# A step's blocks of fields made by one GpSimd product instead of eight ScalarE copies

**Profiler page.** One profiled execution on the slowest core, in us unless ns is written; L12 is line 12 of the kernel. 1 busy time (PEld: TensorE's weight loads), 2 busy tenths in 40 slices (PEclk: granted clock), 3 DMA queues, 4 the chain that ended last, 5 costly groups with the idle time before them and its releaser, 6 DMA issues.

```text
span 706.7 us, 10397 instructions
## 1 busy us (share of the span) xinstructions
PE 681.2 (96%) x2773; PEld 499.6 (71%) x2773; DVE 577.3 (82%) x1976; ACT 350.1 (50%) x1055; POOL 424.1 (60%) x396
## 2 busy tenths in 40 slices
PE   3789999999999999999999999999999999999998
PEld 3756677777777776777777776777777777778583
DVE  6467999989999998989893598989999999999400
ACT  2164454565546464756361263755555555546303
POOL 6437878645888788458886278535445454545400
PEclk9999999999999999999999999999999999999999
DMA  5814330002331210013330120003330202000000
GB/s 144 296 29 104 102 103 17 3 1 71 107 103 44 62 50 4 1 32 104 102 88 4 29 80 5 0 2 100 101 96 19 85 21 79 1 0 1 0 1 0
DMA packets 29536, 38.73 MB, mean 55 GB/s; under 512 B 9774, under 2 KB 15043, under 8 KB 29222
## 3 DMA queue, kind: packets, MB, share of 16 engines
q1 hardware_dynamic: 23742, 36.14, 16.7%
q0 software_dynamic: 4352, 1.12, 2.1%
q10 hardware_dynamic: 1384, 0.82, 0.4%
HBM read 10.09 MB, written 0.00 MB: 14 GB/s over the span
## 4 chain that ended last, share of the span: by engine, by line
PE 83%; DVE 11%; DMA 3%; issue 1%; SPq 1%; ACT 1%; ACTq 0%
PE y_ps L431 18%; PE y_ps L433 18%; PE y_ps L432 17%; PE acc L413 14%; DVE prod L719 7%; PE z_ps L447 5%; PE g_ps L440 4%; PE y_ps L553 2%; DMA g_sum<-in_L_rec_W 1%; DMA rep<-in_tbl 1%; DVE x_tail L693 1%; DVE z L697 1%; SPq L289 1%; DVE w_tail L659 1%; PE y_ps L494 1%
## 5 line engine op out<-in xcount | busy, mean ns | idle before, releaser
L719 DVE SCALAR_TENSOR_TENSOR prod<-y_ps,x_p,prod 128x128 f32<-128x128 f32 x1600 | 435.8, 341 | 48.4 <-PE y_ps L433 46.2
L854 ACT ACTIVATE prod<-y_ps,x_p 128x128 f32<-128x128 f32 x768 | 219.6, 369 | 274.7 <-PE y_ps L433 272.6
L431 PE MATMUL y_ps<-w_head,x_head 128*128 128x512 f32 (+1 forms) x640 | 306.8, 479 | 4.2 <-DVE prod L719 4.1
L433 PE MATMUL y_ps<-w_head,x_tail 128*128 128x512 f32 (+1 forms) x640 | 249.6, 390 | 0.0
L432 PE MATMUL y_ps<-w_tail,x_head 128*128 128x512 f32 (+1 forms) x640 | 249.1, 389 | 0.0
L345 POOL TENSOR_TENSOR prod<-prod 128x896 f32<-128x896 f32 x64 | 135.7, 2120 | 172.2 <-DVE prod L719 171.5
L335 POOL DMA_INDIRECT emb<-in_tbl,idx x136 | 140.7, 1035 | 55.5 <-issue 29.8
L431 PEld LDWEIGHTS y_ps<-w_head,x_head 128*128 128x128 f32 x640 | 120.3, 188 | 60.3 <-DVE prod L719 20.1
L432 PEld LDWEIGHTS y_ps<-w_tail,x_head 128*128 128x128 f32 x640 | 120.6, 188 | 45.8 <-issue 23.6
L433 PEld LDWEIGHTS y_ps<-w_head,x_tail 128*128 128x128 f32 x640 | 120.2, 188 | 26.1
L413 PE MATMUL acc<-z_ring,w_tiles 117*128 117x512 f32 (+1 forms) x224 | 114.4, 594 | 1.5 <-DVE z_ring L681 1.5
(11 more groups left out here) (93 smaller groups left out, 290.7 us busy)
## 6 DMA issues: line engine op xcount, KB each, us to landing
rep<-x_sb SPq DMA_DIRECT2D x350, 78.0 KB
g_sum<-in_L_rec_W SPq DMA_DIRECT2D x2, 2496.0 KB, 12.4
emb<-in_tbl,idx POOLq DMA_INDIRECT x136, 2.7
rep<-in_W_top SPq DMA_DIRECT2D x1, 768.0 KB, 4.8
z_ring<-in_L_rec_W SPq DMA_DIRECT2D x1, 760.5 KB, 5.6
rep<-in_tbl ACTq DMA_DIRECT2D x7, 78.1 KB
rep<-in_W_top SPq DMA_DIRECT2D x1, 512.0 KB, 5.4
rep<-in_tbl SPq DMA_DIRECT2D x6, 78.1 KB
```

The lines of the kernel that those rows point to most:

```text
L431: pe.matmul(dst, head, wh, start=True, stop=False)
L433: pe.matmul(dst, tail, wh, start=False, stop=True).then_inc(y_ready, 1)
L719: nc.vector.scalar_tensor_tensor(lane, src, x0_scalar(t, j), lane, ALU.mult, ALU.add).then_inc(dve_done, 1)
L854: nc.scalar.activation(prod[:, t % 2, i], y_ps[(t * BANKS + k) % SLOTS][:, m * H:(m + 1) * H], ACT.Copy, scale=x0_scalar(t, j)).then_inc(a ...
```

**Old kernel.**

| What | Before |
|---|---|
| Median of 3 runs | 710.04 us (709.27 to 710.15) |
| The profiled execution, its own time | 708.59 us |
| Its span, first to last instruction | 706.7 us |
| TensorE matmuls busy | 681.2 us (96%) |
| VectorE busy | 577.3 us (82%) |
| GpSimd busy | 424.1 us (60%) |
| ScalarE busy | 350.1 us (50%) |
| Chain that ended last | PE 83%, DVE 11%, DMA 3%, ACT 1% |

**Reference program.**

```python
def _cin_layer(X0, Xi, W, b):
    H = W.shape[0]
    F0_, Fi = (X0.shape[1], Xi.shape[1])
    Wr = W.reshape(H, F0_, Fi)
    return jnp.einsum('hjk,bjd,bkd->bhd', Wr, X0, Xi) + b[None, :, None]
...
e = jnp.stack([tbl_0[ids[:, 0]], ..., tbl_38[ids[:, 38]]], axis=1)   # (512, 39, 16)
Xi = X0 = e
for W, b in Ws:                                                      # three layers
    Xi = _cin_layer(X0, Xi, W, b)
    res.append(Xi.sum(axis=2))
z = jnp.concatenate(res, axis=1)
h = jnp.concatenate([z, dense_ctx], axis=1)
h = jnp.maximum(h @ W_top1 + b_top1, 0.0)
h = jnp.maximum(h @ W_top2 + b_top2, 0.0)
y = h @ W_top3
```

**Modification.**

`blocks(s)` moves from ScalarE's program to GpSimd's. Before, ScalarE makes column b_ of the blocks with one scaled copy, eight copies a step, spread over the step's first two tiles. After, GpSimd makes all eight in one product of the fields, broadcast along the columns, and the mask, broadcast along tiles and fields; it stands in front of `add_up` of the step's first tile. The semaphores that it waits for, and the one that it raises, are the same.

```diff
-BLK_OPS = {2: 2, 5: 1, 8: 1}
...
+            def blocks(s):
+
+                pool.wait_ge(x0p_made, s + 1)
+                wait(pool, g_summed, TPS * (s - 1))
+                pool.wait_ge(consts_made, 1 + 2 * TPS)
+                shape = [P, TPS, NF, GB]
+                nc.gpsimd.tensor_tensor(x0_blk[:, s % 2, :, 0:NF, :], x0_p[:, s % 3].unsqueeze(3).to_broadcast(shape),
+                                        mask[:].unsqueeze(1).unsqueeze(1).to_broadcast(shape), ALU.mult).then_inc(blk_made, 1)
+
             for t in range(TILES):
+                if t % TPS == 0:
+                    blocks(t // TPS)
                 add_up(t)
...
-            def blocks(s, b_):
-                if b_ == 0:
-                    act.wait_ge(x0p_made, s + 1)
-                    wait(act, g_summed, TPS * (s - 1))
-                    act.wait_ge(consts_made, 1 + 2 * TPS)
-                ins = nc.scalar.activation(x0_blk[:, s % 2, :, 0:NF, b_],
-                                           x0_p[:, s % 3], ACT.Copy,
-                                           scale=mask[:, b_:b_ + 1])
-                if b_ == GB - 1:
-                    ins.then_inc(blk_made, 1)
...
-                blk = 0
...
-                    if g < 2:
-                        for _ in range(BLK_OPS[k]):
-                            blocks(s, g * (GB // 2) + blk)
-                            blk += 1
```

**Estimate beforehand.** The prediction took TensorE to bound the kernel where the change acts. Its sum was 710.0 us, minus 0 for relieving ScalarE, plus 1 for delays, 711 us; it predicted 710.9 us, range 708.8 to 716.5 us.

**Outcome.** New time over old: 1.0138, so slower.

| What | Before | After |
|---|---|---|
| Median | 710.1 us (709.27 to 713.42, 4 runs) | 719.79 us (719.14 to 721.08, 4 runs) |
| Ratio, after to before | | 1.0138, 95% interval 1.0107 to 1.0169 |
| Profiled execution, its span | 706.7 us | 719.3 us |
| VectorE's 107 z_ring products (see below), busy | 75.2 us | 87.5 us |
| ScalarE busy | 350.1 us | 298.3 us |

The change makes the kernel slower by 9.7 us. The z_ring products are VectorE's products of two tensors in SBUF, from which TensorE makes the first layer of the next step. The profiled execution of after is the slowest of its four, that of before is 1.5 us faster than its median, so the spans differ by more than the medians.

The account below looks back on a forecast made before the run.

Parts of the forecast that it names:

- TensorE bounds the kernel, and relieving ScalarE is worth nothing.: From 70 to 670 us TensorE is busy nearly throughout; taking 69.9 us of copies off ScalarE gains 0 us.
- the prediction's way to 707 us: ScalarE's copies delay its y banks by up to 1.2 us, costing TensorE 0.2 us per step; over 0.2% faster: chance 0.15.
- The product takes 2.9 us.: GpSimd's new block product, 1248 elements a partition: 2.9 us each, 46 us for all 16, if the broadcasts are free.
- Delay counts only where the sum of a tile comes too late for VectorE's tile after next: about 1 us.: Six steps starting among gathers: late sums delay VectorE, as tile 32's may delay tile 34; more likely about 1 us lost.
- the prediction's bound for them: The six steps that start among gathers lose at most some 5 us through late GpSimd additions.
- The first step's product falls into GpSimd's wait: 0 us.: The first step's product falls into GpSimd's wait before tile 0 and costs 0 us.
- The last steps' products fall into idle time: 0 us.: The last steps' products fall into GpSimd's idle time and cost 0 us.
- 715 us and more come only from a product of twice the estimate.: A GpSimd product costing twice the estimate would give 715 us and more; slower by over 0.2%: chance 0.38.

**Why the prediction missed.**

The prediction was 710.9 us, at most 716.5, for a kernel that took 719.8. The main cause of the loss: GpSimd's tensor_tensor instructions and VectorE's product of two SBUF tensors (z_ring, from which TensorE makes the next step's first layer) run one after the other, never beside each other, and the block product pushed GpSimd's 2.12 us addition to just where that z_ring product comes. VectorE's time for the same 107 z_ring products rose from 75.2 to 87.5 us. With fifteen of the products moved one tile earlier and step 0's blocks made by ScalarE as before, the kernel took 710.15 us, a ratio of 0.9975 to 1.0026 to the kernel before, with nearly the same work on GpSimd.

Point by point (a step of the kernel is four of its 64 tiles):

- *TensorE bounds the kernel, and relieving ScalarE is worth nothing.* It held. With 112 of ScalarE's 128 copies left out and nothing in their place the kernel took 708.66 us beside 709.76, a ratio of 0.9953 to 1.0001, and every tile but one started within 0.1 us of its time before. So the prediction's way to 707 us, by copies that hold up TensorE unseen, is not what they did. ScalarE's wait for TensorE's y banks only grew with the change, from 272.6 to 332.6 us.
- *The product takes 2.9 us.* It took 2.35 us. The estimate extended the additions' 2.16 ns for each further element. The product differs from them in that it multiplies and that both its operands are broadcast; which of the two makes it cheaper was not measured. The error was on the safe side.
- *Delay counts only where the sum of a tile comes too late for VectorE's tile after next: about 1 us.* This step failed. That limit never bound: no wait of VectorE for a sum is in the trace. Even in the step that lost most, tile 32's sum was done at 383.69 us and tile 34 began at 388.56 us, after a wait for TensorE. The cost came inside the duration of a VectorE instruction, in each of the six steps that start among gathers: the z_ring product there took 1.86 to 3.10 us in place of 0.67 to 0.94. These steps lost 5.25 us together. That the prediction's bound for them was some 5 us is luck, as it stood for another mechanism. With the products of 2.35 us moved one tile earlier, where GpSimd had a gap, the same tiles lost 0.84 us.
- *The first step's product falls into GpSimd's wait: 0 us.* This step failed too. GpSimd was not waiting: before the change it issued gathers until 72.06 us and began the first addition at 72.16. The product moved that addition back, and a z_ring product of VectorE sat through both, 5.03 us, where it had sat 2.80 us before the change. TensorE ran dry for 3.75 us, and its granted clock was 0.65 from 78 to 82 us, part of the time at 1.2 in place of 2.4 GHz. The tiles of that step lost 3.59 us. With only step 0's blocks given back to ScalarE the kernel took 716.03 us, 3.8 us less.
- *The last steps' products fall into idle time: 0 us.* It held: tiles 40 to 62 took 0.04 us longer.
- *715 us and more come only from a product of twice the estimate.* The product was shorter than estimated, and the range was still left, since the missing mechanism, not the size of the term, set the time.

The Trainium skill, page "SBUF — State Buffer", section "SBUF: two separate sides", describes such a lock: a VectorE instruction with two SBUF inputs and a GpSimd instruction that reads SBUF share a port pair that is "an exclusive lock, not a bandwidth split", and whichever starts first has it for the whole instruction. This case's traces agree on the exclusion: the z_ring products of 2.80 and 5.03 us ended 0.55 and 0.56 us behind the one and the two GpSimd instructions that they had sat through; a GpSimd addition of 0.74 us took 1.28 us where a z_ring product went ahead of it; and VectorE's 1600 products with one input in PSUM took at most 0.354 us each in both traces, at a median of 0.34, whatever GpSimd did. On who goes first the recorded starts agree only in part. The 0.68 us product at 193.49 us went ahead of an addition recorded at 193.47, and the z_ring product of 5.03 us, recorded at 74.21, lost to the block product at 74.31; a gather of GpSimd's had ended as it began. Why it lost stays open. That what the two share is this port is the page's statement; no run here took the port away by itself.

The trace of before already held the sign. One of the 107 z_ring products took 2.80 us and a few 0.8 to 0.94, at a median of 678 ns, each beside a GpSimd addition. A maximum four times the median is worth one look at what ran beside it.

**What to carry to other kernels.**

When work moves to GpSimd, the question is not only whether it has idle time but what its later instructions will run beside. List VectorE's instructions that read two SBUF tensors, and keep GpSimd's large ones clear of them: here one tile earlier, with the first step's blocks left with ScalarE, gave back nearly the whole loss. Such a collision shows in no wait of the instruction that is held. It shows as an instruction whose maximum is far above its median, and behind it in the waits for its result: TensorE's weight loads waited 10.9 us for z_ring products after the change, 2.5 us before.

**What the runs showed of the hardware.**

- A VectorE instruction of 0.68 us can be held through two GpSimd instructions in a row: issued at 74.21, it ended at 79.24, after a product of 2.35 us and an addition of 2.06 us that followed it with no gap in the record. In tile 33 another, issued at 377.85 during the product, sat through the addition behind it too and took 3.10 us. Between two additions of which one waits for the other the record has a gap of about 0.08 us, and there VectorE came in: before the change a z_ring product issued at 184.67 was over at 185.59, 0.55 us behind the addition that ended at 185.04, and the next addition took 1.07 us in place of 0.73. That the missing gap is what kept VectorE out was not tested by itself.
- GpSimd's gathers do not exclude the z_ring product in the same way: before the change one of 0.96 us at 111.32 us and a z_ring product of 0.68 us at 111.80 us overlapped by 0.48 us, and neither was longer than usual.
- A GpSimd product of 1248 elements a partition, with both operands broadcast, took 2.35 us, 1.88 ns an element, beside 2.37 ns for the addition of 896 (2120 ns).
- Apart from such collisions the schedule repeats closely: the 23 tiles behind the last gather (40 to 62) together took the same time within 0.04 us in two kernels whose spans differ by 12.6 us.
